# Range-check sum behind the last down products, constants made in the MLP, and a cheaper expert-bias and weight check

## The chip, the cores and the metric

The kernel runs on one core of a Trainium2 chip. The metric is device time in microseconds. Engines are named as in the profile: PE is TensorE, ACT ScalarE, DVE VectorE, POOL GpSimd, SP the queue that issues most DMAs.

## The reference, cut to what matters

```python
# x: 3125 x 256 nodes, 50000 edges (src, dst), 32 experts with a hidden width of 64
h = (1 + eps) * ln(x) + segment_sum(ln(x)[src], dst)
h = relu(h @ W1 + b1) @ W2 + b2                  # 256 -> 512 -> 256
x = x + batchnorm(h) * gamma + beta
xf = ln(x)
idx = argmax(xf @ router_w.T + router_b)         # one of 32 experts per node
h = relu(xf @ EW1[idx] + Eb1[idx])
x = x + relu(h @ EW2[idx] + Eb2[idx])
```

## The kernel before

The kernel has four stages, each a block with one instruction list per engine; engines meet through semaphores, and each engine takes its list in order. Between the stages a value is read from memory and a repair branch is taken only where a check failed.

**Aggregation** (to about 240 us) builds adjacency tiles and sums neighbours into `hT`, 256 features by 3200 nodes.

**MLP** (240 to 326 us) works in 8 groups of 400 nodes. Floats are split into a high and a low float16 part, and each product is three float16 matmuls. Per group, ACT makes the high part of the input (`high`, L890), DVE the low part (`low`, L938) and its statistics (L941), PE does `up` (24 matmuls, L848), ACT does `relu` in four parts (L905) with a high part of each (L900), DVE the low parts of the hidden values (`low_hid`, L947), PE does `down` (24 matmuls, L861), and DVE moves the result to `yT` (`keep`, L954) with its statistics (L959). PE's list is up(0), then up(g), down(g-1) for g from 1 to 7, and down(7).

In the same stage the expert weights are loaded in six chunks by SP (0 and 1 of the first matrix, 2 to 5 of the second, with three staging buffers in `xs`) and split into `e1` and `e2`: in groups 1 to 6 ACT squares a chunk with a sum into `esq` (L881, for a later check of its range) and copies it to its high half (L884), and DVE makes the low half (L992, L995). After group 6, `expert_bias` on ACT takes the 2048 values of the expert bias, loaded twice into one row on two partitions: a Square (L915), a Copy (L917) and a scaled copy in place (L919). DVE joins the two rows to high and low parts in `b1r` (`expert_bias_rows`, L1003), after group 7's `low_hid`. Then DVE does `check_bounds` (L969 to L984), whose last result `brokenp` PE sums over the partitions (L871); DVE copies the sum to `overflow` (L1020), which decides on the first repair branch. `keep(6)` stands between, `keep(7)` behind. On PE the sum L871 stands ahead of `down(7)`.

**Router** (327 to about 394 us): GpSimd first writes constants (L1257 to L1284: token numbers, `down32`, `limits`, `slot_id`, `eid`, `valid`, `upper`, `ones_e`, `page_e`, `upper32`, `one_row`, the padding rows `hh`, `hl`, `e1d`, `b1d`). PE and DVE wait for all 15. Batch norm is applied to `yT` by ACT (L1478) and, for half of the first block, by DVE (L1584). Then five blocks of 640 nodes: transposes of `y` (L1318), residual and layernorm, transposes of `x` (L1329), logits (L1339), the choice of an expert (L1620 to L1635), ranks, and `place`, which gives each node its row in `by_expert`; GpSimd writes the nodes there by 25 indirect DMAs (`dispatch`, L1291). At the end `weights_wrong` (L1648, L1650) looks at `esq`, and `extra_slots` (L1656 to L1666) picks up to four experts with more than 128 nodes for an extra page, and copies their weights (L1675 to L1680). `unserved` decides on the second repair branch.

**Pages** (from about 398 us): 36 pages of 128 nodes in 18 pairs are loaded (L1244), normalised (L1531), transposed (L1405), multiplied with their expert's weights (L1419, L1423, L1435), and written out by GpSimd, two indirect DMAs per pair (L1302).

Of the kernel before, what the change touches and what calls it, by code (L numbers as in the profile page):

```python
# [40 lines left out]
HS2 = 16.0  # L41
W2S = 256.0
W1_SQUARES = 225.0
W2_SQUARES = 62500.0
# [29 lines left out]
def gnn_moe_kernel(nc, x, src, dst, eps, gw1, gb1, gw2, gb2, gamma, beta, rw, rb, ew1, eb1, ew2, eb2, out):  # L74
# [26 lines left out]
    by_expert = nc.dram_tensor("by_expert", [NE * STRIDE * P, XW], F32, kind="Internal").ap()  # L101
    page_of = by_expert.rearrange("(q p) d -> p q d", p=P)
# [13 lines left out]
    def sem(name, ctx):  # L116
        return ctx.enter_context(nc.semaphore(name))

    with top:
# [20 lines left out]
        esq = sb("esq", [P, ECH + 1], F32)  # L140
# [598 lines left out]
        b1r = sb("b1r", [2, NE + 1, EH], F16, experts)  # L739
        xflat = xs[:].rearrange("p t d -> p (t d)")  # L740
        with ExitStack() as ctx:
# [23 lines left out]
            b1rows = b1r[:, 0:NE, :].rearrange("p e h -> p (e h)")  # L765
            ebraw = xflat[0:2, 0:NE * EH]
            low_row = sb("low_row", [2, 2], F32, ctx)
# [5 lines left out]
            s_esq = sem("expert_squares_summed", ctx)  # L773
            s_ebx = sem("expert_bias_scaled", ctx)
# [26 lines left out]
            @block.gpsimd  # L801
            def _(pool):
                pool_.memset(esq[:], 0.0).then_inc(s_ezero, 1)  # L803
                pool_.memset(e1[:, :, :, NE, :], 0.0).then_inc(s_ezero, 1)
                pool_.memset(b1r[:, NE, :], 0.0).then_inc(s_ezero, 1)
                pool_.iota(low_row[:, 0:1], [[0, 1]], base=0, channel_multiplier=int(B1S),
                           allow_small_or_imprecise_dtypes=True).then_inc(s_ezero, 1)
                pool_.iota(low_row[:, 1:2], [[0, 1]], base=1, channel_multiplier=-2,
                           allow_small_or_imprecise_dtypes=True).then_inc(s_ezero, 1)

            @block.sync
            def _(sp):
                for c in range(ECH):
                    n, raw = raw_of(c)
                    if c >= 3:
                        sp.wait_ge(s_elo, c - 2)
                        sp.wait_ge(s_esq, c - 2)
# [10 lines left out]
                sp.wait_ge(s_elo, 4)  # L828
                sp.wait_ge(s_esq, 4)
                sp.dma_start(ebraw, eb1.rearrange("(a e) h -> a (e h)", a=1).broadcast_to([2, NE * EH]))\  # L830
                  .then_inc(s_eb, 16)
# [8 lines left out]
            def _(pe):  # L840
# [26 lines left out]
                for g in range(1, GROUPS):  # L867
                    up(g, g % 2, True)
                    down(g - 1, (g - 1) % 2, g >= 2)
                pe.wait_ge(s_broken, 1)  # L870
                pe_.matmul(up_ps[0:1, 0, 0:1], brokenp[:], ones32[:], start=True, stop=True).then_inc(s_over, 1)  # L871
                down(GROUPS - 1, (GROUPS - 1) % 2, True)

            @block.scalar
            def _(act):
                def expert_high(c):
# [3 lines left out]
                    act.wait_ge(s_ezero, 5)  # L880
                    act_.activation(halves_of(c)[0], shaped(c, raw), ACT.Square,  # L881
                                    accum_out=esq[0:n, c:c + 1]).then_inc(s_esq, 1)
                    act.wait_ge(s_esq, c + 1)
# [28 lines left out]
                def expert_bias():  # L912

                    act.wait_ge(s_eb, 16)
                    act_.activation(b1rows, ebraw, ACT.Square, accum_out=esq[0:2, ECH:ECH + 1]).then_inc(s_esq, 1)  # L915
                    act.wait_ge(s_esq, ECH + 1)
                    act_.activation(b1rows, ebraw, ACT.Copy, scale=B1S).then_inc(s_ebx, 1)  # L917
                    act.wait_ge(s_ebx, 1)
                    act_.activation(ebraw, ebraw, ACT.Copy, scale=low_row[:, 0:1]).then_inc(s_ebx, 1)  # L919

                high(0, 0, False)
                high(1, 1, False)
                for g in range(GROUPS):
# [5 lines left out]
                    if g == ECH:  # L929
                        expert_bias()  # L930

            @block.vector
            def _(vec):
# [52 lines left out]
                def expert_low(c):  # L986
                    n, raw = raw_of(c)
                    hi, lo = halves_of(c)
                    vec.wait_ge(s_ehi, c + 1)
                    if c < C1S:  # L990
                        for k in range(KD):
                            last = dve.scalar_tensor_tensor(out=lo[:, :, k], in0=shaped(c, raw)[:, :, k], scalar=W1S,  # L992
                                                            in1=hi[:, :, k], op0=ALU.mult, op1=ALU.subtract)
                    else:
                        last = dve.scalar_tensor_tensor(out=lo, in0=shaped(c, raw), scalar=W2S, in1=hi, op0=ALU.mult,  # L995
                                                        op1=ALU.subtract)
                    last.then_inc(s_elo, 1)

                def expert_bias_rows():

                    vec.wait_ge(s_ezero, 5)
                    vec.wait_ge(s_ebx, 2)
                    dve.scalar_tensor_tensor(out=b1rows, in0=b1rows,  # L1003
                                             scalar=low_row[:, 1:2], in1=ebraw, op0=ALU.mult, op1=ALU.add)
# [11 lines left out]
                expert_bias_rows()  # L1016
# [103 lines left out]
        with ExitStack() as ctx:  # L1120
# [17 lines left out]
            down32 = sb("down32", [P, NE], F32, ctx)  # L1138
            valid = sb("valid", [P, NE], F16, ctx)
            upper = sb("upper", [P, P], F16, ctx)  # L1140
            picked = sb("picked", [P, LB, NE], F32, ctx)
            over = sb("over", [NE, 2], F32, ctx)
            limits = sb("limits", [NE, 2], F32, ctx)
            chosen = sb("chosen", [NE, EXTRA], F32, ctx)
            slot_id = sb("slot_id", [NE, EXTRA], F32, ctx)
# [734 lines left out]
```

## Time and profile before

| | us |
|---|---|
| median of 3 runs | 491.83 (491.74 to 493.93) |
| the profiled execution | 494.27 |
| its span | 492.7 |
| PE busy | 375.1 (76%) |
| DVE busy | 314.7 (64%) |
| ACT busy | 262.8 (53%) |
| POOL busy | 98.3 (20%) |
| mean granted TensorE clock | 0.845 of full |

The busy shares are means over stages with different limits. Of the span, the first 240 us are aggregation; nothing in the change stands there. What matters is read from the MLP stage and from what comes right behind it: who waits for whom there, at which clock TensorE runs, and in which order each engine takes its work.

### The profile page before, as it was taken

The page shows a single profiled execution, that of the slowest core. Times are in us where ns is not written, and L with a number is a line of the kernel's source. Part 1 is how long each engine was busy: PE and PEld are TensorE (multiplying, and loading weights), DVE is VectorE, ACT ScalarE, POOL GpSimd, SP SyncE. Part 2 cuts the span into 40 slices and gives each one's busy share as a digit, 9 for nine tenths or more (in the row PEclk, how much of TensorE's full clock was granted, in tenths as well). Part 3 has the DMA queues.
Part 4 walks back from the last instruction along what each step waited for, and adds up shares of the span by engine and source line. Part 5 has one row for each costly group of instructions (what it writes and reads, how often), then busy time and mean ns, then how long its engine had stood idle before and what let it go on. Part 6 is the DMA issues. An engine that isn't in the chain of part 4 may idle for free. (4 is left out here: it accounts for less than half of the span.)

```text
span 492.7 us, 8176 instructions
## 1 busy us (share of the span) xinstructions
PE 375.1 (76%) x2605; PEld 243.5 (49%) x2605; DVE 314.7 (64%) x698; ACT 262.8 (53%) x473; POOL 98.3 (20%) x116
## 2 busy tenths in 40 slices
PE   0025877999999999999499999147778139999960
PEld 0004555666666666665255555024445127777740
DVE  4699896866767577740369997646884315666640
ACT  1146784666566556650189999426843035555520
POOL 6740060000000000000000000020065703555551
PEclk9999997999999999999799999575998655555555
DMA  7799900000000000000351210000022250433110
GB/s 218 228 156 283 277 24 1 2 0 1 0 1 1 0 1 0 1 0 1 104 117 43 57 35 0 0 3 1 1 86 77 98 177 24 139 114 110 53 41 6
DMA packets 34174, 30.59 MB, mean 62 GB/s; under 512 B 12260, under 2 KB 30881, under 8 KB 34126
## 3 DMA queue, kind: packets, MB, share of 16 engines
q1 hardware_dynamic: 30372, 21.93, 17.8%
q0 software_dynamic: 3760, 8.13, 4.8%
q8 instruction: 23, 0.38, 0.3%
q14 instruction: 19, 0.16, 0.1%
HBM read 14.98 MB, written 16.58 MB: 64 GB/s over the span
## 5 line engine op out<-in xcount | busy, mean ns | idle before, releaser
L282 PE MATMUL h_ps<-at,xhl 128*128 (+1 forms) x800 | 149.4, 336 | 0.1
L321 ACT ACTIVATE at<-build_ps 128x500 f32 (+1 forms) x160 | 103.8, 730 | 63.4 <-PE build_ps L275 62.9
L282 PEld LDWEIGHTS h_ps<-at,xhl 128*128 (+1 forms) x800 | 75.9, 99 | 49.3 <-issue 2.9
L245 DVE TENSOR_TENSOR zoh<-iota,z 128x1008 f16<-128x1008 f16 x80 | 56.6, 708 | 44.9 <-PE build_ps L275 44.4
L275 PE MATMUL build_ps<-zoh,soh 128*128 128x126 f16 x640 | 54.2, 232 | 13.0 <-DVE soh L245 11.6
L275 PEld LDWEIGHTS build_ps<-zoh,soh 128*128 128x128 f16 x640 | 45.6, 104 | 25.5 <-DVE soh L245 11.5
L245 DVE TENSOR_TENSOR soh<-iota,slo 128x1024 f16<-128x1024 f16 x80 | 57.2, 715 | 0.0
L1302 POOL DMA_INDIRECT out_dram<-yT,hT x36 | 37.4, 1038 | 51.0 <-DVE yT L1709 45.2
L848 PE MATMUL up_ps<-hs,w1s 128*128 128x400 f16 x192 | 35.3, 343 | 6.9 <-DVE hs L938 6.9
L861 PE MATMUL down_ps<-hids,w2s 128*128 128x400 f16 x192 | 36.2, 348 | 0.0
L803 POOL MEMSET esq<- 128x7 f32 x1 | 0.1, 104 | 165.5 <-issue 165.5
L1291 POOL DMA_INDIRECT by_expert<-xt,row x25 | 25.0, 999 | 38.0 <-DVE row L1645 31.6
L1531 ACT ACTIVATE hT<-hT 128x256 f32<-128x256 f32 x36 | 19.4, 589 | 23.7 <-DMA hT<-by_expert 23.7
L1405 PE MATMUL y_ps<-ident,hT 128*128 128x128 f32 x72 | 19.0, 419 | 16.0 <-ACT hT L1531 16.0
L848 PEld LDWEIGHTS up_ps<-hs,w1s 128*128 128x128 f16 x192 | 19.2, 101 | 22.0 <-DVE hs L938 7.3
L1687 DVE SCALAR_TENSOR_TENSOR xl<-y_ps,xh 128x512 f16<-128x512 f32 x18 | 12.4, 692 | 25.6 <-ACT xh L1542 25.6
L861 PEld LDWEIGHTS down_ps<-hids,w2s 128*128 128x128 f16 x192 | 19.4, 102 | 15.3 <-issue 2.8
L178 PE MATMUL h_ps<-ident,rowsf 128*128 128x128 f32 x10 | 3.4, 445 | 30.2 <-ACT rowsf L505 30.2
L1423 PE MATMUL x_ps<-xh,e 128*128 128x128 f16 x128 | 26.2, 306 | 0.0
L947 DVE SCALAR_TENSOR_TENSOR hids<-hid,hids 128x400 f16<-128x400 f32 x32 | 17.1, 570 | 10.8 <-ACT hids L900 10.7
L1405 PEld LDWEIGHTS y_ps<-ident,hT 128*128 128x128 f32 x72 | 15.2, 225 | 17.3 <-ACT hT L1531 16.4
L464 POOL TENSOR_TENSOR xhl<-xs,xhl 128x1280 f16<-128x1280 f32 x5 | 14.9, 2991 | 35.3 <-ACT xhl L514 35.3
(220 smaller groups left out, 573.9 us busy)
## 6 DMA issues: line engine op xcount, KB each, us to landing
by_expert<-nobody SPq DMA_DIRECT2D x2, 4144.0 KB, 25.7
hT<-by_expert SPq DMA_DIRECT2D x16, 259.0 KB, 3.1
xt<-in_x_dram SPq DMA_DIRECT2D x4, 640.0 KB, 5.9
xs<-in_L_ffn_W_dram SPq DMA_DIRECT2D x4, 512.0 KB
w<-in_L_gnn_W_dram SPq DMA_DIRECT2D x2, 512.0 KB, 7.6
out_dram<-yT,hT POOLq DMA_INDIRECT x36, 2.6
hT<-by_expert SPq DMA_DIRECT2D x4, 129.5 KB, 2.5
xt<-in_x_dram SPq DMA_DIRECT2D x1, 512.0 KB
```

What stands on the lines that cost most here:

```text
L245: dve.tensor_tensor(to[:, u].rearrange("p b (i two) -> p b i two", two=2), iota16[:, 0:n].rearrange("p (i two) -> p i two", two=2).unsquee ...
L275: last = pe_.matmul(self.build_ps[:, u, b // QUAD, (b % QUAD) * ZP:(b % QUAD + 1) * ZP], self.soh[:, u, b, :], self.zoh[:, u, b, :], start ...
L282: last = pe_.matmul(self.h_ps[:, g % 2, k, 0:GN], xhl[:, bass.ds(t, 1), part, k * P:(k + 1) * P].rearrange("p a b -> p (a b)"), self.at[:, ...
L321: act_.activation(to.rearrange("p t (b r) -> p b t r", r=W), fr.rearrange("p b (t r) -> p b t r", r=W), ACT.Copy).then_inc(self.s_at, 1)
L848: last = pe_.matmul(up_ps[:, m, 0:GN], w1s[:, a, k, m * P:(m + 1) * P], hs[:, u, b, k, :], start=(k == 0 and i == 0), stop=(k == KD - 1 an ...
L861: last = pe_.matmul(down_ps[:, u, f, 0:GN], w2s[:, a, m, f * P:(f + 1) * P], hids[:, u, b, m, :], start=(m == 0 and i == 0), stop=(m == KH ...
L947: dve.scalar_tensor_tensor(out=hids[:, u, 1, m, :], in0=hid[:, u, m, :], scalar=HSCALE, in1=hids[:, u, 0, m, :], op0=ALU.mult, op1=ALU.sub ...
L1291: pool_.indirect_dma_start(by_expert, bass.IndirectOffsetOnAxis(ap=row[0:n, t:t + 1], axis=0), xt[0:n, t, :], None).then_inc(s_disp, 16)
L1302: pool_.indirect_dma_start(out, bass.IndirectOffsetOnAxis(ap=xg[:, i, q, ID:XW].bitcast(I32), axis=0), og[:, i, q, :], None, bounds_check= ...
L1405: last = pe_.transpose(t_ps[:, j % 2, (k * PAIR + q) * P:(k * PAIR + q + 1) * P], xn[:, j % 2, q, :].rearrange("p (d k) -> p k d", k=KD)[: ...
L1423: last = pe_.matmul(to, we[:, part, k, e:e + 2, :].rearrange("p e h -> p (e h)"), x_[:, j % 2, k, q, :], start=False, stop=(k == KD - 1 an ...
L1531: act_.activation(xn[:, j % 2, q, :], xg_[:, 0:D], ACT.Identity, bias=xg_[:, NMR:NMR + 1], scale=xg_[:, RSTD:RSTD + 1]).then_inc(s_pn, 1)
```

## The change

- **Order on PE:** the sum of `brokenp` stands behind `down(7)` instead of ahead of it. The code of DVE around it stays: `check_bounds`, `keep(6)`, wait for the sum, copy to `overflow`, `keep(7)`.
- **Constants:** all but the four padding memsets are made by GpSimd in the MLP's block, behind its own memsets. DVE no longer waits for them; PE waits for the four that are left ahead of the first page transpose instead of ahead of the first transpose of `y`.
- **Expert bias:** it is loaded once as 32 x 64 on 32 partitions, as SP's first DMA of the stage. ACT copies it to a high part ahead of relu(0), DVE makes the low part after chunk 5 in group 6, and SP writes both to DRAM and reads them back into the two rows of `b1r`.
- **Weight range:** no Squares; each low-part operation of DVE also sums its output into a column of `esum` (9 columns). `weights_fit` asks that all sums are finite. `HS2` is halved.

```diff
-HS2 = 16.0
+HS2 = 8.0
-        esq = sb("esq", [P, ECH + 1], F32)
+        esum = sb("esum", [P, 9], F32)
@@ MLP, GpSimd
+                pool_.iota(xt[:, :, ID:XW].bitcast(I32), [[P, T], [1, 1]], base=0, channel_multiplier=1)\
+                     .then_inc(s_rc, 1)
...
+                pool.wait_ge(s_rc, 11)
+                pool_.affine_select(out=upper32[:], in_=ones_e[:], compare_op=ALU.is_gt, fill=0.0,
+                                    base=0, pattern=[[1, NE]], channel_multiplier=-1).then_inc(s_rc, 1)
+                pool.wait_ge(s_rc, 12)
@@ MLP, SP
+                sp.dma_start(ebraw[:], eb1).then_inc(s_eb, 16)
                 for c in range(ECH):
...
                         sp.wait_ge(s_elo, c - 2)
-                        sp.wait_ge(s_esq, c - 2)
...
-                sp.dma_start(ebraw, eb1.rearrange("(a e) h -> a (e h)", a=1).broadcast_to([2, NE * EH]))\
-                  .then_inc(s_eb, 16)
+                sp.wait_ge(s_ebhi, 1)
+                sp.dma_start(bias_rows[0], ebhi[:]).then_inc(s_ebrow, 16)
+                sp.wait_ge(s_eblo, 1)
+                sp.dma_start(bias_rows[1], eblo[:]).then_inc(s_ebrow, 16)
+                sp.wait_ge(s_ebrow, 32)
+                sp.dma_start(b1r[:, 0:NE, :], bias_rows).then_inc(s_ebrow, 16)
+                sp.wait_ge(s_ebrow, 48)
@@ MLP, PE
+                down(GROUPS - 1, (GROUPS - 1) % 2, True)
                 pe.wait_ge(s_broken, 1)
                 pe_.matmul(up_ps[0:1, 0, 0:1], brokenp[:], ones32[:], start=True, stop=True).then_inc(s_over, 1)
-                down(GROUPS - 1, (GROUPS - 1) % 2, True)
@@ MLP, ACT
-                    act_.activation(halves_of(c)[0], shaped(c, raw), ACT.Square,
-                                    accum_out=esq[0:n, c:c + 1]).then_inc(s_esq, 1)
-                    act.wait_ge(s_esq, c + 1)
                     act_.activation(halves_of(c)[0], shaped(c, raw), ACT.Copy,
                                     scale=W1S if c < C1S else W2S).then_inc(s_ehi, 1)
...
-                    act_.activation(b1rows, ebraw, ACT.Square, accum_out=esq[0:2, ECH:ECH + 1]).then_inc(s_esq, 1)
-                    act.wait_ge(s_esq, ECH + 1)
-                    act_.activation(b1rows, ebraw, ACT.Copy, scale=B1S).then_inc(s_ebx, 1)
-                    act.wait_ge(s_ebx, 1)
-                    act_.activation(ebraw, ebraw, ACT.Copy, scale=low_row[:, 0:1]).then_inc(s_ebx, 1)
...
                 high(1, 1, False)
+                act.wait_ge(s_eb, 16)
+                act_.activation(ebhi[:], ebraw[:], ACT.Copy, scale=B1S).then_inc(s_ebhi, 1)
                 for g in range(GROUPS):
@@ MLP, DVE
                             last = dve.scalar_tensor_tensor(out=lo[:, :, k], in0=shaped(c, raw)[:, :, k], scalar=W1S,
-                                                            in1=hi[:, :, k], op0=ALU.mult, op1=ALU.subtract)
+                                                            in1=hi[:, :, k], op0=ALU.mult, op1=ALU.subtract,
+                                                            accum_out=esum[0:n, i:i + 1])
...
+                    dve.scalar_tensor_tensor(out=eblo[:], in0=ebraw[:], scalar=B1S, in1=ebhi[:], op0=ALU.mult,
+                                             op1=ALU.subtract, accum_out=esum[0:NE, 8:9]).then_inc(s_eblo, 1)
...
-                expert_bias_rows()
+                    if g == ECH:
+                        expert_bias_low()
@@ router, GpSimd: the list moved to the MLP is taken out; what stays
                 pool_.memset(hh[EH:EH + 1], HS2).then_inc(s_c, 1)
                 pool_.memset(hl[EH:EH + 1], 0.0).then_inc(s_c, 1)
-                pool.wait_ge(s_c, 13)
+                pool.wait_ge(s_c, 2)
                 pool_.memset(e1d[:, :, :, EXTRA, :], 0.0).then_inc(s_c, 1)
                 pool_.memset(b1d[:, EXTRA, :], 0.0).then_inc(s_c, 1)
@@ router, PE
+                    pe.wait_ge(s_fit, 1)
...
-                pe.wait_ge(s_c, 15)
                 for u in range(UNITS):
                     turn_y(u)
...
+                pe.wait_ge(s_c, 4)
                 turn(0)
@@ router, DVE
-                    link(dve.tensor_reduce(unfit[:, 1:2], slots_ps[:, 2 * EXTRA + 1:2 * EXTRA + 4], AX.X, ALU.add))
-                    dve.tensor_tensor(unserved[:], unfit[:, 0:1], unfit[:, 1:2], ALU.add)
+                    link(dve.tensor_scalar(unfit[:, 1:2], slots_ps[:, 2 * EXTRA + 2:2 * EXTRA + 3], P * 9 - 0.5, None,
+                                           ALU.is_lt))
+                    link(dve.tensor_tensor(unfit[:, 0:1], unfit[:, 0:1], unfit[:, 1:2], ALU.add))
+                    dve.tensor_tensor(unserved[:], unfit[:, 0:1], slots_ps[:, 2 * EXTRA + 1:2 * EXTRA + 2], ALU.add)
...
-                vec.wait_ge(s_c, 15)
```

## Rows read from the trace of the kernel before

**Rows 1.** Waits from 238 to 332 us: total us, times, longest us.

```profile
PE up_ps L871 <- DVE brokenp L984: 10.7, 1, 10.7
DVE hs L938 <- issue: 4.8, 1, 4.8
```

**Rows 2.** Windows: length, then PE, PEld, DVE, ACT, POOL busy, PEclk, DMA, GB/s.

```profile
262.50:270.60 8.10, 8.10 (x50) 4.67 (x49) 8.10 (x14) 8.07 (x16) 0.00 (x0) 1.00 0.26 66
308.00:318.00 10.00, 0.00 (x0) 0.00 (x0) 5.71 (x18) 5.59 (x13) 0.00 (x0) 0.58 0.00 0
```

**Rows 3.** Timeline of PE and ACT from 299 us: start, us, engine, line, operation.

```profile
299.17 4.22 PE L848 MATMUL up_ps<-hs,w1s 128*128 128x400 f16 x24
299.80 1.91 ACT L881 ACTIVATE e<-xs 65x2048 f16<-65x2048 f32 x1
...
303.23 4.22 PE L861 MATMUL down_ps<-hids,w2s 128*128 128x400 f16 x24
303.65 1.89 ACT L915 ACTIVATE b1r<-xs 2x2048 f16<-2x2048 f32 x1
...
309.51 0.57 ACT L905 ACTIVATE hid<-up_ps,b 128x400 f32<-128x400 f32 x1
```

**Rows 4.** Timeline of DVE over one group of the MLP.

```profile
264.39 2.02 DVE L947 SCALAR_TENSOR_TENSOR hids<-hid,hids 128x400 f16<-128x400 f32 x4
...
268.40 0.97 DVE L938 SCALAR_TENSOR_TENSOR hs<-hT,hs 128x800 f16<-128x800 f32 x1
...
272.51 1.05 DVE L947 SCALAR_TENSOR_TENSOR hids<-hid,hids 128x400 f16<-128x400 f32 x2
```

**Rows 5.** Timeline of DVE and PE at the end of the MLP.

```profile
314.17 2.33 DVE L1003 SCALAR_TENSOR_TENSOR b1r<-b1r,low_row,xs 2x2048 f16<-2x2048 f16 x1
...
317.84 0.08 DVE L982 DVE_READ_ACCUMULATOR breaks<-hidsum 128x1 f32 x1
...
318.04 1.17 DVE L954 TENSOR_SCALAR yT<-down_ps,b 128x400 f32<-128x400 f32 x2
...
318.17 0.19 PE L871 MATMUL up_ps<-ones,brokenp 128*1 128x1 f32 x2 [10.72 <-DVE brokenp L984]
...
318.30 6.63 PE L861 MATMUL down_ps<-hids,w2s 128*128 128x400 f16 x24
...
320.08 0.13 DVE L1020 CAST overflow<-up_ps 1x1 int32<-1x1 f32 x1
...
324.97 0.63 DVE L954 TENSOR_SCALAR yT<-down_ps,b 128x400 f32<-128x400 f32 x1 [1.82 <-PE down_ps L861]
325.52 0.89 DVE L959 BATCH_NORM_STATS2 bstats<-yT 128x6 f32<-128x325 f32 x2
```

**Rows 6.** Timeline of ACT, POOL and PE at the start of the router.

```profile
329.76 2.55 ACT L1478 ACTIVATE yT<-yT,shiftB,scaleB 128x640 f32<-128x640 f32 x3 [1.41 <-DVE shiftB L1580]
...
330.63 0.14 POOL L1284 MEMSET b1d<- 2x64 f16 x1
...
331.15 1.09 PE L1318 MATMUL y_ps<-ident,yT 128*128 128x128 f32 x4 [6.22 <-POOL b1d L1284]
```

**Rows 7.** Windows of the router's blocks 0 and 2 and of the pages.

```profile
331.00:346.25 15.25, 10.68 (x38) 6.41 (x38) 9.61 (x39) 9.71 (x18) 0.00 (x0) 0.58 0.01 2
353.37:361.27 7.90, 5.83 (x39) 3.49 (x40) 6.99 (x28) 4.79 (x10) 3.62 (x4) 1.00 0.14 50
402.00:420.00 18.00, 17.57 (x103) 12.75 (x104) 9.62 (x19) 10.87 (x25) 4.12 (x4) 0.50 0.33 106
```

**Rows 8.** Timeline of ACT at the start of the MLP.

```profile
240.15 1.63 ACT L890 ACTIVATE hs<-hT 128x800 f16<-128x800 f32 x2 [19.70 <-PEq L332]
...
246.94 0.60 ACT L905 ACTIVATE hid<-up_ps,b 128x400 f32<-128x400 f32 x1 [5.17 <-PE up_ps L848]
```

**Rows 9.** DMA issues: queue, count, KB each, median us from issue to landing.

```profile
xs<-in_L_ffn_W_dram SPq DMA_DIRECT2D x2, 0.5 KB, 9.3
```

**Rows 10.** Timeline of DVE and POOL at the end of the router.

```profile
386.46 0.14 DVE L1666 TENSOR_SCALAR extra_page<-l_ps 1x4 int32<-1x4 f32 x1
...
390.90 0.97 POOL L1291 DMA_INDIRECT by_expert<-xt,row  x1 [0.30 <-issue]
```

## What I predict, and from what

> **What bounds the kernel now.** I read the waits of the stretch in which the changed code runs first. One entry stands out: TensorE idles 10.7 us until DVE's `brokenp`, for a one-column matmul that sums the range checks [rows 1]. The windows tell what kind of stretch it ends. In an MLP group TensorE is busy all 8.10 us at full clock, and ScalarE 8.07 us too; later come 10 us with no matmul at all and a mean clock of 0.58 [rows 2]. So the MLP is bound by TensorE until the last down products but one, and after that by whoever holds back `brokenp`.
>
> The timeline names it. down(6) starts at 303.23 and ends at 307.45. ScalarE reaches relu(7) only at 309.51: from 299.80 it did the Square and the Copy of expert chunk 5, from 303.65 three passes over the expert bias, on two partitions, 5.9 us together [rows 3]. The last products, down(7), need the low parts that follow relu(7) by about 1.7 us, so ScalarE would hold them until about 311 whatever the order on TensorE. DVE then adds its own pass over the bias rows (2.33 us from 314.17), check_bounds, and only then `brokenp`. TensorE takes its queue in order and has down(7) behind that matmul of 318.17: it starts at 318.30, at half clock, 6.63 us instead of 4.22 [rows 3, 5].
>
> **Part 1, ScalarE and DVE in the MLP.** Removed from ScalarE: a Square of 1.91 us and its accumulator read per chunk, and in the bias all three wide passes [rows 3]. In their place stands one Copy of 32 x 64 elements; no row shows that form, so I bound it by nothing and by the 0.57 of a 128x400 activation [rows 3] and take 0.2, ahead of relu(0) where ScalarE has no other work. Until down(6) all this earns nothing, for TensorE is full anyway. Then it does: up(7) runs from 299.17, its four parts are ready 1.02 us apart until 303.39. ScalarE, without its Squares, is done with chunk 5 by then less 4 us, and follows them: relu(7) part 0 at 300.3, part 3 at about 303.5, the last high part near 304.6.
>
> DVE comes next. Its group is 8.12 us without a pause: low parts from 264.39, keep, bn_stats, low, bn_stats, the chunk's low parts, next group at 272.51 [rows 4]. Now each chunk operation also gives a sum; reading it is 0.08 us in check_bounds [rows 5], at most two per group, so a group takes 8.12 to 8.28. Four more groups from 272.51, less the low (0.97) that group 6 lacks and plus 0.2 for the new bias low part, put the low parts of group 7 at 304.2 to 304.9, done by 307.0. A sum that costs nothing, or even a faster form, would change nothing, since part 0 is there 2 us before TensorE asks.
>
> **Part 2, the order on TensorE.** down(7) no longer stands behind the check. It can start 4.06 us after down(6) did (the spacing of 299.17 and 303.23), at 307.29. TensorE has no gap, so I take full clock: 4.22 us, end at 311.51, against 318.30 + 6.63 = 324.93 [rows 3, 5]. That is 13.4 us: 11.0 of earlier start, 2.4 of clock.
>
> Part of it is given back. DVE does check_bounds (1.6 us) to 308.6 and keep(6) (1.17 + 1.04) to 310.8, and then waits for the moved matmul before it copies `overflow`; keep(7) is queued behind that wait. Formerly its first half ran under the second half of down(7), and only 1.48 us followed the products (324.93 to 326.41). Now there follow the matmul (0.19), the hand-over (0.05), the copy (0.13, next start 0.1 later), two keeps at 0.55 spacing and 0.89 of bn_stats: 313.9 [rows 5]. The MLP ends 326.41 - 313.9 = **12.5 us** earlier.
>
> **Part 3, router constants.** GpSimd made them after the MLP, and TensorE's first transpose waited for the last of 15, `b1d`, from 330.63 to 330.77; it began at 331.15 [rows 6]. Now four memsets remain there, waited for only before the pages. What is late next is apply_bn: the first of ScalarE's three (2.55 us from 329.76) ends at 330.61. So 0.16 us is gained, 0.2 with rounding, between 0 and 0.5 by how fast the hand-over from ScalarE is. In the MLP the constants stand behind three memsets on GpSimd, which has nothing else to do there until dispatch; nobody waits for them before the router, 70 us later. If GpSimd were needed there, they would cost some 3 us.
>
> **Part 4, bias through DRAM.** One small load stands ahead of the chunk loads on SP, three small transfers behind the last chunk; ScalarE takes chunk 0 only in group 1. The last chunk is asked for in group 4, some 30 us before the MLP's end, so even at 9.3 us each [rows 9] the three end ahead of it. New is that ScalarE waits for the load ahead of relu(0). It begins the stage at 240.15 and relu(0) is due 6.8 later [rows 1, 8]; a late load would hold up(1) behind it, one to one. The slowest small load in the list of transfers took 9.3 us [rows 9], which would cost 9.3 + 0.2 - 6.8 = 2.7. This one is first in its queue, so I take none.
>
> **Part 5, extra_slots.** One more small DVE operation and a wait of TensorE for `fits`, made earlier in DVE's own order. Its cover is GpSimd's dispatch: extra_page is ready at 386.60, and dispatch still issues at 390.90 [rows 10], before the pages can be loaded. Cost zero; without this cover 0.2.
>
> **The unknowns.** DVE sits 4.8 us ahead of its first MLP operation with no releaser in the profile, though ScalarE's first high part is done about 2.7 us before that ends [rows 1, 8]. The new load and the longer GpSimd list shift what runs beside it; between -2.7 (gone) and +1, I take 0. The Trainium skill's Runtime: NRT & Kernel Launch, section Instruction fetch mechanics, says that a taken branch to a target that isn't at hand makes the sequencer fetch it by DMA before it goes on; such a branch lies just ahead. No row here names the cause, and the pause would stay where it is by that rule too.
> The clock in the router: the first block takes 15.25 us at a mean clock of 0.58, a later one 7.90 [rows 7]. TensorE idles about as long before it as now, so I take the same start at half clock. A rise sooner or later within this block gives -1.5 to +2; by TensorE's 10.7 busy us in it, nearly all at half clock, half of the difference to a later block's 5.8.
>
> **Sum.** 12.5 + 0.2 = 12.7. The profiled execution took 494.27 us, its span 492.7, so 1.57 lie around it; the new span is 480.0, or 481.6 with what lies around. The median of the runs is 2.44 below the profiled one: 491.83 - 12.7 = **479.1 us**. The range, 475.5 to 482.0, takes in 2.7 + 0.9 below and 2.9 above.
>
> **Rivals.** (a) A new wait takes part of the gain: the bias load is late ahead of relu(0) (2.7), or a second pause like DVE's (up to 4.8) falls behind the MLP: 482 to 485. For it: that pause exists at the MLP's start; against: after the MLP the next stage begins within a microsecond now. 0.07. (b) down(7) meets another late input, and only the removed bias passes count, 5.9 + 2.33 = 8.2: 483.6. Against: the 2 us of slack. 0.03. (c) The page stage at full clock. It runs at half for all its 74 us with TensorE nearly full [rows 7], 4.1 us for each of 18 pairs of pages. If the shifted start let the clock rise, a pair would be bound by GpSimd's two issues of 1.3 us [rows 10], about 2.9 with a hand-over: 18 x 1.2 = 21 less, 458. The whole stage saw no rise: 0.03. (d) Slower: the clock stays at half through the router. A block has 5.8 us of TensorE work at full clock in 7.9, so up to 11.7 at half; four blocks give +15, and 479.1 + 15 = 494, above now. It decides as soon as it takes more than 12.7, in the fourth block. The clock rose there before, after the same work: 0.03. (e) The change doesn't do what it says: the new sums find good weights unfit, and the repair branch behind the router recomputes all experts, far slower. The sums of low parts are tiny against the bound: 0.01.
>
> **Chances.** The forecast has 0.83. Half a percent, 2.5 us, is about what a measurement of this kernel can tell from no change. Faster: forecast, (a), (b) and (c), 0.95 with rounding; same 0.02, the middle of (d); slower 0.03.
>
> **What would show it.** TensorE's wait for `brokenp` gone, down(7) starting 4.06 us after down(6), at clock 1.0; `overflow` copied behind it; the MLP's last bn_stats ending near 314; the first transposes waiting for apply_bn; no Squares on ScalarE. The forecast is wrong if the first relu waits for a DMA, if DVE's group grows beyond 8.6 us (its low parts then come too late), or if the clock in the router or the pages isn't what it is now.

## The result and the profile after

| us | before | after |
|---|---|---|
| median | 492.63 (491.74 to 493.93, 4 runs) | 474.81 (471.93 to 480.55, 4 runs) |
| the profiled execution | 494.27 | 471.93 |
| its span | 492.7 | 470.4 |
| mean granted TensorE clock | 0.845 | 0.879 |

The ratio is 0.9617, with a 95% interval of 0.9543 to 0.9691: faster, and by more than the forecast of 479.1. The after runs are not one cluster: 471.93, 472.77, 476.85 and 480.55, at mean clocks of 0.879, 0.88, 0.865 and 0.855. Everything below turns on that spread, so every run of a group counts here; medians are over all of them, while the ratios leave out runs that the comparison marks as disturbed.

I cut both profiled spans at the same events:

| stretch | before, us | after, us | difference | predicted |
|---|---|---|---|---|
| start to the end of aggregation | 238.90 | 237.90 | -1.00 | 0 |
| MLP, to its last bn_stats | 87.51 | 74.74 | -12.77 | -12.5 |
| to the router's first transpose | 4.74 | 4.68 | -0.06 | -0.2 |
| to ACT's first operation of the pages | 69.61 | 69.16 | -0.45 | 0 |
| pages, to the last output DMA's issue | 81.34 | 73.26 | -8.08 | 0 |
| tail | 10.6 | 10.6 | 0.0 | 0 |

Aggregation has no edit, and its end lies between 235.78 and 238.90 us in the profiles of all kernels. The MLP came out as forecast. The surplus is in the pages, where nothing was edited but one wait and the value of the scale `HS2`.

The timeline of PE, ACT and DVE at the end of the MLP of after, to set beside [rows 3] and [rows 5] (start, us, engine, line, operation, idle before it):

```profile
298.12 4.22 PE L883 MATMUL up_ps<-hs,w1s 128*128 128x400 f16 x24
...
299.41 0.59 ACT L936 ACTIVATE hid<-up_ps,b 128x400 f32<-128x400 f32 x1 [1.82 <-PE up_ps L883]
...
302.18 1.04 DVE L969 SCALAR_TENSOR_TENSOR hids<-hid,hids 128x400 f16<-128x400 f32 x2
...
302.18 8.28 PE L896 MATMUL down_ps<-hids,w2s 128*128 128x400 f16 x48
...
306.03 0.16 DVE L1006 TENSOR_REDUCE brokenp<-broken 128x1 f32<-128x5 f32 x1
306.11 1.17 DVE L976 TENSOR_SCALAR yT<-down_ps,b 128x400 f32<-128x400 f32 x2
...
310.39 0.19 PE L907 MATMUL up_ps<-ones,brokenp 128*1 128x1 f32 x2
310.62 0.15 DVE L1047 CAST overflow<-up_ps 1x1 int32<-1x1 f32 x1 [2.38 <-PE up_ps L907]
...
311.77 0.87 DVE L981 BATCH_NORM_STATS2 bstats<-yT 128x6 f32<-128x325 f32 x2
```

down(6) and down(7) are one group of 48 matmuls without a gap, at full clock. relu(7) starts at 299.41 where it was 309.51. `brokenp` is ready at 306.19, long before the sum asks for it at 310.39, and DVE then waits 2.38 us for that sum with keep(7) queued behind: the give-back that the prediction counted.

The windows of the same group of the MLP, of the router's first block, and of three parts of the pages of after (columns as in [rows 2]):

```profile
262.50:270.60 8.10, 8.10 (x50) 4.68 (x49) 8.10 (x16) 6.79 (x15) 0.00 (x0) 1.00 0.31 66
...
317.30:332.00 14.70, 10.38 (x38) 6.33 (x38) 9.48 (x38) 9.62 (x17) 0.00 (x0) 0.59 0.01 2
386.00:394.00 8.00, 5.80 (x34) 4.16 (x34) 2.09 (x4) 5.87 (x12) 0.00 (x0) 0.50 0.71 227
394.00:411.00 17.00, 15.41 (x158) 12.39 (x157) 14.06 (x30) 11.41 (x28) 10.49 (x10) 1.00 0.33 99
411.00:454.00 43.00, 41.58 (x242) 29.67 (x242) 26.84 (x55) 22.15 (x51) 23.70 (x23) 0.50 0.31 96
```

The MLP's group keeps its length with the sums in it (two more records on DVE), and ACT's 8.07 has become 6.79. In the pages the clock is 0.50 until 394, then 1.00 for 17 us, then 0.50 again. At full clock there are 158 matmuls in 17 us, at half 242 in 43. In [rows 7] the clock was 0.50 throughout (402 to 420 us). The profile's page shows the clock over the whole span in 40 slices, first of before, then of after.

```profile
PEclk9999997999999999999799999575998655555555
```

```profile
PEclk9999997999999999999979999995998757955555
```

What a pair of pages costs at either clock is seen in the timeline of POOL's output DMAs of after, two per pair:

```profile
402.27 0.98 POOL L1297 DMA_INDIRECT out_dram<-yT,hT  x1 [0.30 <-DVE yT L1706]
...
404.85 0.98 POOL L1297 DMA_INDIRECT out_dram<-yT,hT  x1 [0.31 <-issue]
...
430.84 0.98 POOL L1297 DMA_INDIRECT out_dram<-yT,hT  x1 [1.70 <-DVE yT L1706]
...
434.91 0.98 POOL L1297 DMA_INDIRECT out_dram<-yT,hT  x1 [1.70 <-DVE yT L1706]
```

At full clock a pair takes 2.58 us at the least, bound by GpSimd's own issues; at half clock 4.07, with GpSimd idle 1.70 before each pair. That is rival (c) of the prediction, which had put 2.9 on a pair at full clock, for a part of the stage. The high clock ended when ACT waited 3.50 us for a page's load and TensorE stood for 2.74 us:

```profile
411.00 1.09 ACT L1527 ACTIVATE hT<-hT 128x256 f32<-128x256 f32 x2 [3.50 <-DMA hT<-by_expert]
...
412.14 1.13 PE L1401 MATMUL y_ps<-ident,hT 128*128 128x128 f32 x4 [2.74 <-ACT hT L1527]
```

So there were two questions: which part of the change shortened the MLP, and why the clock rises in the pages. "A rise" below means that the granted clock went to full within the pages. It is seen in a profile; in the other runs it is read from the mean clock, which is 0.862 at most in the profiles without a rise. All kernels below compute the reference's result; where one does more work than the kernels shown, the result of that work is not used.

### The profile page after: what moved, and what is told of

Same layout as the page of the kernel before. It is cut to its first block and busy times, and to the rows that moved or that the text cites. A ratio compares the mean times of both kernels' runs of the same rounds, so it can differ in the third digit from the quotient of the medians.

```text
span 470.4 us, 8163 instructions
## 1 busy us (share of the span) xinstructions
PE 362.0 (77%) x2605; PEld 236.4 (50%) x2605; DVE 310.5 (66%) x707; ACT 246.1 (52%) x458; POOL 98.9 (21%) x114
## 5 line engine op out<-in xcount | busy, mean ns | idle before, releaser
L1297 POOL DMA_INDIRECT out_dram<-yT,hT x36 | 38.6, 1073 | 41.7 <-DVE yT L1706 34.6
L896 PE MATMUL down_ps<-hids,w2s 128*128 128x400 f16 x192 | 33.6, 333 | 0.0
L1401 PE MATMUL y_ps<-ident,hT 128*128 128x128 f32 x72 | 16.6, 377 | 19.1 <-ACT hT L1527 19.1
L936 ACT ACTIVATE hid<-up_ps,b 128x400 f32<-128x400 f32 x32 | 19.0, 593 | 12.1 <-PE up_ps L883 12.1
L1401 PEld LDWEIGHTS y_ps<-ident,hT 128*128 128x128 f32 x72 | 13.2, 220 | 20.2 <-issue 16.4
L1419 PE MATMUL x_ps<-xh,e 128*128 128x128 f16 x128 | 22.2, 272 | 0.0
```

The source lines that it names most:

```text
L896: last = pe_.matmul(down_ps[:, u, f, 0:GN], w2s[:, a, m, f * P:(f + 1) * P], hids[:, u, b, m, :], start=(m == 0 and i == 0), stop=(m == KH ...
L936: act_.activation(hid[:, u, m, :], up_ps[:, m, 0:GN], ACT.Relu, bias=b1[:, m:m + 1], scale=1.0 / (WSCALE * HSCALE), accum_out=hidsum[:, ba ...
L1297: pool_.indirect_dma_start(out, bass.IndirectOffsetOnAxis(ap=xg[:, i, q, ID:XW].bitcast(I32), axis=0), og[:, i, q, :], None, bounds_check= ...
L1401: last = pe_.transpose(t_ps[:, j % 2, (k * PAIR + q) * P:(k * PAIR + q + 1) * P], xn[:, j % 2, q, :].rearrange("p (d k) -> p k d", k=KD)[: ...
L1419: last = pe_.matmul(to, we[:, part, k, e:e + 2, :].rearrange("p e h -> p (e h)"), x_[:, j % 2, k, q, :], start=False, stop=(k == KD - 1 an ...
```

## The experiments on the MLP

**The order alone**, in the kernel before:

```diff
+                down(GROUPS - 1, (GROUPS - 1) % 2, True)
                 pe.wait_ge(s_broken, 1)
                 pe_.matmul(up_ps[0:1, 0, 0:1], brokenp[:], ones32[:], start=True, stop=True).then_inc(s_over, 1)
-                down(GROUPS - 1, (GROUPS - 1) % 2, True)
```

> The kernel before with one edit: the sum of brokenp stands behind down(7) on TensorE. Length of the MLP is counted from the end of the aggregation's last hT operation to the end of the MLP's last bn_stats: 87.5 us before, 74.7 after the change. Theory 1 (ScalarE's Squares and its three wide bias passes bind, the order alone is worth little): down(7) starts when the late relu(7) has been split, at about 72.9 us into the MLP, at half clock; with the wide bias pass and the checks of DVE still ahead of keep(7) the MLP takes about 83.6, 4 us shorter. Theory 2 (the order is what binds): nearly all of the 12.8 us come from it, the MLP takes about 75.

Median 486.75 (486.07 to 489.26, 4 runs) for 493.64, ratio 0.987 (0.9816 to 0.9925), which counts as the same at 2%; the MLP took 83.05 us for 87.51. From the timeline of ACT and PE in this kernel:

```profile
306.25 0.57 ACT L905 ACTIVATE hid<-up_ps,b 128x400 f32<-128x400 f32 x1
...
308.66 0.67 PE L861 MATMUL down_ps<-hids,w2s 128*128 128x400 f16 x3 [4.45 <-DVE hids L947]
...
309.57 5.37 PE L861 MATMUL down_ps<-hids,w2s 128*128 128x400 f16 x21 [0.24 <-DVE hids L947]
```

The wait for `brokenp` is gone, and 4.45 us of it came back as a wait for the low parts. ACT, with its Squares and its passes over the bias ahead of it, comes to relu(7) only at 306.25, so the order alone earns 4.5 of 12.8 us. There was no rise in the pages.

**The order undone**, all else of the change kept (the same diff turned round, in the kernel after):

> The changed kernel with the sum of brokenp back ahead of down(7). Theory 1 (the relief of ScalarE and DVE is the whole gain): brokenp is ready within 0.1 us of down(6)'s end, so TensorE loses nothing, keep(7)'s first half runs under down(7) again and the MLP takes 74.2 to 74.7. Theory 2 (the order binds): at least 1.3 us longer, the distance that the prediction's own times put between down(6)'s end and the end of the checks, and up to 11 us.

Median 479.77 (460.77 to 482.17, 4 runs); MLP 74.18 us, which is 0.6 less than with the order. PE and DVE:

```profile
301.31 4.22 PE L896 MATMUL down_ps<-hids,w2s 128*128 128x400 f16 x24
...
305.18 0.16 DVE L1006 TENSOR_REDUCE brokenp<-broken 128x1 f32<-128x5 f32 x1
...
305.47 0.19 PE L906 MATMUL up_ps<-ones,brokenp 128*1 128x1 f32 x2
305.59 4.23 PE L896 MATMUL down_ps<-hids,w2s 128*128 128x400 f16 x24
```

With ACT and DVE relieved, `brokenp` is ready at 305.34 and down(6) ends at about 305.5: the sum fits between the down products and nobody waits. The reordering therefore adds nothing to the relief. It costs a little, since `overflow` and keep(7) now wait for all of down(7): the two profiles with the old order and the relief have an MLP of 73.97 and 74.18 us, the seven with the new order and nothing put back on ACT 74.66 to 74.99.

**Which relief.** First three wide passes on ACT ahead of relu(7) again:

```diff
+                    if g == ECH:
+                        act.wait_ge(s_elo, 5)
+                        for i in range(3):
+                            act_.activation(xflat[0:2, 2048:4096], xflat[0:2, 0:2048], ACT.Copy,
+                                            scale=B1S).then_inc(s_wide, 1)
+                            act.wait_ge(s_wide, i + 1)
```

> The changed kernel with three wide copies (2 x 2048, dead work) back on ScalarE behind chunk 5's copy, where the bias passes were. The Squares stay away. If only the sum of all ScalarE work counts: relu(7) begins 6 us later than in the changed kernel less the 1.8 us that it idled there, its first low part is still there about when down(6) ends, and the MLP grows by 0 to 2.5 us. If the bias passes alone were the cause of the 10.7 us wait, it grows by 6 or more.

Median 481.31 (480.03 to 482.9, 4 runs), ratio 0.9735 (0.9685 to 0.9784), MLP 75.83 us. The timeline of ACT and PE:

```profile
298.53 5.78 ACT L957 ACTIVATE xs<-xs 2x2048 f32<-2x2048 f32 x3
...
304.34 0.59 ACT L937 ACTIVATE hid<-up_ps,b 128x400 f32<-128x400 f32 x1
...
308.69 3.22 PE L897 MATMUL down_ps<-hids,w2s 128*128 128x400 f16 x18 [0.24 <-DVE hids L976]
```

5.8 us more on ACT cost 1.1: without its Squares ACT comes to the passes early enough, and relu(7) is held only to 304.34. The Squares without the passes were not tried, nor was DVE's own wide pass (2.33 us) by itself.

Then the Squares as well:

```diff
+                    act_.activation(halves_of(c)[0], shaped(c, raw), ACT.Square,
+                                    accum_out=dump6[0:n, c:c + 1]).then_inc(s_esq, 1)
+                    act.wait_ge(s_esq, c + 1)
                     act_.activation(halves_of(c)[0], shaped(c, raw), ACT.Copy,
```

> The changed kernel with the Squares and the three wide copies back on ScalarE as dead work; the order on TensorE, the cheap bias on DVE and the constants stay as changed. Theory 1: down(7) waits again for relu(7), the MLP takes about 82 us, 7 more than the changed kernel. Theory 2 (order): it stays at 75.

Median 468.06 (463.79 to 474.93, 4 runs), ratio 0.9446 (0.9383 to 0.951), yet the MLP took 81.49 us, 6.8 more than in after:

```profile
308.85 6.40 PE L899 MATMUL down_ps<-hids,w2s 128*128 128x400 f16 x24 [4.45 <-DVE hids L981]
```

The same 4.45 us wait as with the order alone, and down(7) takes 6.40 us, most of it at half clock. This kernel is 6.8 us slower in the stage that was edited, yet its median is below the 474.81 of after (466.65 when after ran again, below): in each of its four runs the clock rose in the pages (mean clocks 0.878 to 0.917). The MLP result is thus read from stage lengths, not from totals.

| kernel | order | ACT's extra work | MLP, us |
|---|---|---|---|
| before | old | Squares, passes | 87.51 |
| order alone | new | Squares, passes | 83.05 |
| ACT's work back | new | Squares, passes | 81.49 |
| passes back | new | passes | 75.83 |
| after | new | none | 74.74, again 74.91 |
| order undone | old | none | 74.18 |

**Router constants** made by GpSimd in the router again, and waited for there by PE and DVE (`pe.wait_ge(s_rc, 12)` and `pe.wait_ge(s_c, 4)` ahead of the transposes of `y`); and the kernel after once more, on the same chip:

> The changed kernel with GpSimd's constants back at the router's start, and TensorE and DVE waiting for all of them there as before. By the prediction the router's first transpose starts 0.2 us later (0 to 0.5) after the MLP's end: 4.74 us behind the last bn_stats against 4.68. If the constants were worth more, it is visible in that distance. The rest of the time is as the changed kernel's, save for the clock in the pages.

> The changed kernel itself, for the spread of its time. Theory P (the clock rises in the page stage in some executions only, by where its opening burst of matmuls falls): the executions lie in groups, some near 480 us with a mean clock of about 0.855, some near 472 with 0.88. Rival (the change itself lets the clock rise each time): all lie near 472.

The transposes in the kernel with the constants back:

```profile
316.84 0.14 POOL L1279 MEMSET b1d<- 2x64 f16 x1
...
317.55 2.62 PE L1313 MATMUL y_ps<-ident,yT 128*128 128x128 f32 x10 [7.01 <-POOL b1d L1279]
```

From the MLP's end to the first transpose it is 4.94 us with the constants back, and 4.68 and 4.96 in the two profiles of after. Over all profiles this distance lies between 4.41 and 4.94 with the constants in the router and between 4.41 and 4.96 with them in the MLP, so the move can't be told from nothing. The times go by the pages: 467.24 (457.72 to 476.73, 4 runs, all with a rise, the slowest by little at most), and after again 479.56, 471.55, 461.75, 459.01, 481.07, 458.74, a median of 466.65. Two groups near 480 and 472 were expected; three of its runs lie lower than both.

## The experiments on the pages

**Entered at full clock.** PE has nothing to do for some 16 us before the pages. 72 dead matmuls fill that, in after and in before:

```diff
+                for i in range(72):
+                    pe_.matmul(y_ps[:, i % 2, :], ones16[:],
+                               e1[:, 0, 0, 0:8, :].rearrange("p e h -> p (e h)"), start=True, stop=True,
+                               skip_group_check=True)
                 turn(0)
```

> The changed kernel with 72 dead matmuls of 512 columns on TensorE between extra_slots and the first page, so that it enters the page stage at full clock. Theory P: the pages start at full clock, GpSimd's two issues bind (2.6 to 2.9 us per pair instead of 4.06) until TensorE runs into a page whose load waits for a store; about 470 us, and a narrow spread. Rival (the stage doesn't depend on the clock at its start): no change against the changed kernel, 472 to 480. If the dead matmuls overrun the gap, the first transposes start late by up to 1 us.

> The kernel before with the same 72 dead matmuls ahead of the pages. Theory P: the clock in the pages has nothing to do with the change, so the kernel before gains too: 8 to 20 us, to between 472 and 484. Rival (only the changed kernel's page stage can run at full clock): 492 as before.

In after: 465.73 (459.57 to 466.37, 6 runs), against 466.65 (458.74 to 481.07) for after itself on the same chip. In before: 475.49 (472.46 to 483.37, 4 runs), against 494.08 for before on the same chip. Windows of the pages of the first of the two:

```profile
387.00:405.00 18.00, 17.07 (x159) 12.94 (x157) 11.67 (x25) 14.53 (x33) 5.22 (x5) 1.00 0.40 125
405.00:421.00 16.00, 13.43 (x128) 10.07 (x128) 12.42 (x28) 10.91 (x26) 12.54 (x12) 1.00 0.55 157
421.00:454.00 33.00, 27.41 (x165) 19.34 (x163) 19.10 (x39) 13.56 (x31) 19.56 (x20) 0.51 0.26 83
```

So the low clock was indeed what kept the pages long in before: the unchanged MLP and router with TensorE kept busy ahead of the pages give back 18.6 us. In after the dead work takes away the slow runs, and the median, in which four of six runs had a rise anyway, hardly moves. The dead work lasted 18.48 us and held the first page up by some 2 (its transpose at 389.92 for 387.72), more than the 1 us that was expected, and the clock still fell at 421. The Trainium skill's TensorE: Matmul & The Clock Gate, section Why this matters for your kernels, asks for no long idle gaps between bursts of matmuls, so that throughput doesn't drop within a kernel. The runs of before agree, where filling this gap moved the median by 18.6 us; in after it moved it by 0.9.

**Is it the wait?** The one edit near the pages is PE's wait for the padding constants ahead of them. Before got such a wait (`pe.wait_ge(s_c, 15)` ahead of `turn(0)`), and after had its own moved ahead of the router:

> The kernel before with one wait of TensorE on the constants, long fulfilled, ahead of the first page transpose, where the changed kernel has one. In the profiles the first page transpose follows ScalarE's first page by 1.14 us in the kernel before and by 1.24 in the changed one, and the clock rose in the pages in 1 of the 22 executions of the kernel before but in 7 of the 10 of the changed one. Theory W (this 0.1 us, from the wait, puts the opening burst where the clock rises more easily): 1.24 us, and several of the six executions fall to 472 to 485 us. Rival (the share of rises hangs on something else, or on chance between groups of executions): all near 493.

> The changed kernel with TensorE's wait on the four page constants back ahead of the first transpose of y, where the kernel before had it, and none ahead of the first page. Theory W: the distance is 1.14 us again, and most of the six executions show no rise, near 480 us. Rival: as the changed kernel, spread from 459 to 481. It also shows whether four memsets instead of fifteen constants still delay the router's first transpose: no more than 0.2 us.

Not by itself. With the wait, before had a rise in 2 of 6 runs (471.82, 481.13; the others 491.91 to 495.2); without it, after had one in 3 of 6 (458.41 to 459.85; the others 478.63 to 480.64). These counts are too small to exclude a little effect.

**Is it the place in time?** ACT waits for the first pages' load, makes dead copies, and then goes on. First two copies of 128 x 640, 1.36 us, in after; then one of 128 x 256, 0.42 us, in before and in after:

```diff
+                act.wait_ge(s_in[0], page_bytes(0))
+                act_.activation(xT[:, 0, 0, 0:256], xT[:, 1, 0, 0:256], ACT.Copy)
                 for j in range(NPR + 3):
```

> The changed kernel with two dead ScalarE copies (128 x 640, 0.85 us each) between the landing of the first pages and their normalisation. If the execution's clock steps lie anywhere relative to the kernel, the share of executions with a rise stays as in the changed kernel, and each is up to 1.7 us longer: 460 to 483. If they are locked to the kernel's course, all six executions show the same.

> The kernel before with one dead ScalarE copy (128 x 256, about 0.4 us) between the landing of the first pages and their normalisation. Theory L (the clock's steps are tied to the course of the kernel, and the place of the stage's opening burst relative to them decides): the first transpose moves from 163.0 to about 163.4 us behind the aggregation's end, where by the profiles so far the burst meets the step as in the changed kernel; most of the six executions fall to 470 to 485 us, though each does more work. Rival (chance): 3 in 33 as before, so a median near 493.

> The changed kernel with the same dead copy. Theory L: the first transpose moves from about 149.5 to 150.1 to 149.9 to 150.5 us behind the aggregation's end, towards the 151.0 at which none of six executions rose; fewer or later rises than in the changed kernel, or about as many if the edge lies beyond 150.5. Rival (chance): 7 in 10 rise.

| | median, us | runs with a rise | before, same chip |
|---|---|---|---|
| after, two copies | 481.06 (479.28 to 482.24) | 0 of 6 | 492.65 |
| before, 0.42 us copy | 474.36 (470.35 to 481.6) | 6 of 6 | 494.6 |
| after, 0.42 us copy | 462.23 (457.56 to 480.62) | 5 of 6 | 494.6 |

The kernel before, with 0.42 us of useless work on its path, is **20 us faster**: ratio 0.9563 (0.9507 to 0.9619). Timeline of ACT and PE, then windows, of that kernel:

```profile
398.23 0.42 ACT L1560 ACTIVATE xT<-xT 128x256 f32<-128x256 f32 x1 [23.75 <-DMA hT<-by_expert]
...
399.69 2.11 PE L1405 MATMUL y_ps<-ident,hT 128*128 128x128 f32 x8 [16.37 <-ACT hT L1531]
```

```profile
401.00:405.00 4.00, 3.57 (x22) 2.43 (x20) 1.67 (x3) 2.64 (x6) 0.00 (x0) 0.50 0.58 195
...
408.00:420.00 12.00, 12.00 (x126) 9.79 (x124) 11.33 (x25) 10.28 (x25) 8.14 (x8) 1.00 0.34 97
...
420.00:430.00 10.00, 8.46 (x82) 6.26 (x81) 7.70 (x18) 7.74 (x18) 7.86 (x8) 1.00 0.57 162
430.00:440.00 10.00, 8.67 (x84) 6.71 (x81) 7.54 (x17) 7.09 (x18) 7.56 (x9) 1.00 0.59 179
```

and the last 20 us of these in before:

```profile
420.00:440.00 20.00, 20.00 (x120) 14.54 (x118) 12.35 (x25) 10.78 (x26) 10.33 (x10) 0.50 0.40 118
```

TensorE is full at half clock there, with 120 matmuls; at full clock it does 166 in the same time and has pauses, and the pages take 60.50 us instead of 81.34.

Where does the first transpose of the pages stand? In each profile without the dead matmuls I took its distance from the last fall of the granted clock ahead of it (in the router's end):

| kernel | fall, us | first transpose, us | distance | rise in the pages |
|---|---|---|---|---|
| wait added | 384.96 | 400.52 | 15.56 | no |
| order alone | 377.80 | 393.72 | 15.92 | no |
| after again | 369.48 | 386.60 | 17.12 | no |
| before | 384.64 | 401.90 | 17.26 | no |
| order undone | 369.08 | 386.40 | 17.32 | no |
| after | 370.22 | 387.72 | 17.50 | yes |
| wait early | 370.38 | 387.92 | 17.54 | yes |
| after, 0.42 us copy | 368.60 | 386.20 | 17.60 | yes |
| constants back | 370.12 | 387.74 | 17.62 | yes |
| before, 0.42 us copy | 382.06 | 399.69 | 17.63 | yes |
| ACT's work back | 374.74 | 392.45 | 17.71 | yes |
| after, two copies | 370.14 | 388.97 | 18.83 | no |
| passes back | 367.88 | 390.31 | 22.43 | no |

The six with a rise lie together, and the seven without on both sides of them. In each of the six the rise came 23.9 us behind that fall, so 6.2 to 6.4 us behind the first transpose. I looked for this order after the runs, and it is one profile of each kernel, so it is a reading that fits them and not a rule. What the two sets of copies show by themselves is that 0.4 to 1.4 us of work ahead of the pages decide on 20: with 0.42, before went from 3 rises in 44 runs of all groups to 6 in 6; with 1.36, after went from 7 in 10 to 0 in 6. With 0.42 after had 5 in 6, which can't be told from its 7 in 10, so there it was the longer work and not a copy as such that went with the loss of the rises, though the two ran on different chips. (Of the 7, the run of 476.85 rose by little at most: its mean clock is 0.865.)

**The best of both.** The old order on PE with the dead matmuls, since the new order had cost 0.6 us:

> The best of both by the runs so far: the changed kernel with the old order of the sum of brokenp (MLP 74.2 instead of 74.7 us) and the 72 dead matmuls ahead of the pages. By the sum of the two: 0.5 below the kernel with the dead matmuls alone, 459 to 466 us, median about 465; within 0.5% of it.

461.75 (458.74 to 466.35, 6 runs), against 492.65 for before on its chip. Its slowest run is below the fastest of the 11 of before, 472.16, and its mean clocks are 0.911 to 0.938. By medians it is 6.3% below before on its own chip; against the two runs of before with a rise alone, 472.16 and 475.56, the ratio is 0.9721 (0.9632 to 0.9809). The expectation was within 0.5% of the dead matmuls alone (465.73). It came out 4.0 us lower, of which the order explains 0.6; the two ran on different chips, and where the rest comes from was not tried.

## Why the prediction missed

- **The step that failed** is the one that left the pages as they were, at half clock, a term put at nothing. In the profile of after the clock was full for 17 us of them, and they took 73.26 us for 81.34. Rival (c) had the mechanism, but a chance of 0.03, on the ground that "The whole stage saw no rise". That was one execution of one kernel. Its price was 18 pairs by 1.2 us, 21 us; in before with its 0.42 us copy the pages took 60.50 for 81.34, which is 20.8. That the two agree is in part luck. The clock was full there for only 44 of the 60.5 us, and a pair then took 2.75 us on average (27 output issues start between 412.80 and 449.87), 1.3 less than at half clock. A full TensorE at half clock for 74 us looked like a settled state, and wasn't: 3 of 44 runs of before itself rise (471.18, 472.16, 475.56), and 7 of 10 of after. Runs of after without a rise took 479.56 to 481.07, close to the forecast of 479.1. The median of 474.81 is a mixture of runs with a rise and one without.
- **MLP, -12.5:** measured -12.77. down(7) followed down(6) without a gap, 4.2 us at full clock; the end was forecast for 313.9 and came at 312.64, 1.0 of it by the earlier end of aggregation.
- **Part 2 had the wrong owner.** The 11.0 + 2.4 us were put down to the order on TensorE. The order alone gives 4.5 us, the relief of ACT and DVE alone 13.3, both together 12.8. The prediction had seen that ACT would hold the low parts "whatever the order", but not the converse, that with ACT relieved `brokenp` would be ready before TensorE could ask. On ACT the relief from the Squares is nearly enough: with the passes kept, the stage lost 1.1.
- **Part 1's small terms:** reading a sum took 0.08 us, and DVE's group took 8.09 (271.48 to 295.76 is three groups and 24.28). Group 7's low parts began at 302.18 against 304.2 to 304.9 expected: 1.0 of it is the earlier start, and 1.0 a step that was missed, that group 6 lacks the statistics of the input (a bn_stats pair of 1.04) along with its low part. It only added slack.
- **Router constants, -0.2:** -0.06 in the profile, within a spread of 0.5 of the same distance.
- **Bias through DRAM, 0:** the Copy ran at 242.42, and relu(0) waited for TensorE, not for it. Rival (a) did not come:

```profile
242.42 0.26 ACT L946 ACTIVATE ebhi<-ebraw 32x64 f16<-32x64 f32 x1 [1.64 <-DMA ebraw<-in_L_ffn_b_dram]
245.62 0.59 ACT L936 ACTIVATE hid<-up_ps,b 128x400 f32<-128x400 f32 x1 [2.94 <-PE up_ps L883]
```

- **DVE's pause at the MLP's start:** it stayed, 4.5 us for 4.8 [rows 1], and no change was forecast. The prediction had named the Trainium skill's Runtime: NRT & Kernel Launch, section Instruction fetch mechanics, on the fetch that a taken branch can need. That the pause stayed fits it, but its cause was not tried.
- **Router's clock and extra_slots, 0:** the first block has 0.59 over 14.70 us, where [rows 7] have 0.58 over 15.25. From the first transpose to the pages it took 69.16 us for 69.61, but 68.41 in after again and 71.62 with the wait added, by other steps of the clock in the router. Rival (d) did not come, nor did (b) and (e).

**Open:** why a fraction of a microsecond ahead of the pages counts; and why runs of one kernel still differ (order undone had 1 rise in 4, wait early 3 in 6). The granted clock's steps keep their place relative to the kernel's own course: in all sixteen profiles the clock fell 2.1 to 2.8 us behind the end of aggregation. The clock records suggest where that comes from, though no run tested it. In aggregation the clock rose for the last time at 77.4 to 81.2 us, TensorE was busy nearly all the time from then on (155.6 of 158 us in before, from 81 to 239 us), and aggregation ended 157.6 to 158.4 us behind that rise. That would tie the kernel's later course to a step of the clock. The experiments shift the pages and fill the gap; none separates what the clock looks at.

## What to carry to other kernels

Where a stage is full on TensorE at half clock, look at the clock as the first suspect and not as a given: price the stage at full clock, look through all runs and not one profile, and try dead matmuls in the idle gap ahead of it. They pay where most runs lack the rise (18.6 us in before), and hardly where most have it (0.9 in after). When an edit far away moves such a stage, take stage lengths from the traces before crediting anybody; here a median of four with 7 us put back into the MLP lay below the median of four without. And of two repairs for one wait, test each alone: the second may be worth nothing once the first is in.

## What was not expected of the hardware

- 0.42 us of dead work ahead of the pages took 20 us off the kernel before (474.36 for 494.6). With 1.36 us of it after had no rise in 6 runs, where it had 7 in 10 without (481.06; on other chips 474.81 and 466.65).
- TensorE's clock, with TensorE full by the profile, stayed at its lower level (1.2 GHz) through the whole stage in some executions (20.00 of 20.00 us busy from 420 to 440 us in before), and in others rose to the upper (2.4 GHz) some 6 us after the stage's first matmul (394.1, with the first transpose at 387.72).
- The time of an activation went by elements per partition: the bias on 32 partitions took 0.26 us (32x64) for what took 1.89 on two (2x2048, [rows 3]), and 65 partitions of the same 2048 took 1.91.
